# Row maxima of two score blocks in one VectorE instruction over two PSUM banks

### What is the reference?

```python
xq = jnp.einsum('btd,hrd->bthr', x, Q)
xk = jnp.einsum('bud,hrd->buhr', x, K)
scores = jnp.einsum('bthr,buhr->bthu', xq, xk) / sqrt(dim)
attn = jax.nn.softmax(scores, axis=3)
return jnp.einsum('bthu,bud,hde->bte', attn, x, VO)
...
x = x + _L0_attn_ref(xn, ...) + _L0_ffn_ref(xn, ...)
```

### Which lines change?

Both matmuls of a half now write their banks behind one wait, for the whole earlier half to have been read, and signal once, behind the second. VectorE takes the maxima of both banks with one instruction, which reads 128 x (2 x 512) and writes two columns of negmax, 32 apart. The counts of the semaphores are halved to match.

```diff
 def maxima(half):                       # VectorE
-    for j in range(half * 2, half * 2 + 2):
-        dve.wait_ge(m_made, s1.n * NT + j + 1)
-        if j == 0 and not s1.at_least(1):
-            dve.wait_ge(pad_ok, 9)
-        elif j == 0:
-            dve.wait_ge(row_ok, s1.n)
-        dve.tensor_reduce(negmax[:, j * 32:j * 32 + 1], M[j % 2], AX.X, ALU.max, negate=True).then_inc(max_ok, 1)
+    dve.wait_ge(m_made, s1.n * 2 + half + 1)
+    if half == 0 and not s1.at_least(1):
+        dve.wait_ge(pad_ok, 9)
+    elif half == 0:
+        dve.wait_ge(row_ok, s1.n)
+    dve.tensor_reduce(negmax[:, :].rearrange("p (j c) -> p j c", c=32)[:, half * 2:half * 2 + 2, 0],
+                      Mboth[:, :].rearrange("p (j t) -> p j t", j=2), AX.X, ALU.max, negate=True).then_inc(max_ok, 1)
...
-    dve.wait_ge(max_ok, s1.n * NT + NT)
+    dve.wait_ge(max_ok, s1.n * 2 + 2)
...
 def maxima(half):                       # TensorE
...
+    if s1.at_least(1) or half:
+        pe.wait_ge(max_ok, s1.n * 2 + half)
     for j in range(half * 2, half * 2 + 2):
-        if s1.at_least(1) or j > 1:
-            pe.wait_ge(max_ok, s1.n * NT + j - 1)
-        pe.matmul(M[j % 2], q_hh[s1.slot][:, j * P:(j + 1) * P],
-                  k_hl[s1.slot][:, :], start=True, stop=True).then_inc(m_made, 1)
+        last = pe.matmul(M[j % 2], q_hh[s1.slot][:, j * P:(j + 1) * P],
+                         k_hl[s1.slot][:, :], start=True, stop=True)
+    last.then_inc(m_made, 1)
...
-    pe.wait_ge(max_ok, NT * (before_experts + 1))
+    pe.wait_ge(max_ok, 2 * (before_experts + 1))
```

### What does the profiler show before the change?

The page is one execution under the profiler, slowest core; times in us unless marked ns, Lnnn a source line. Parts: engine busy times, 40 slices in busy tenths (PEclk is TensorE's granted clock), DMA queues, the critical chain, the costliest instruction groups (busy, mean ns, idle before and its releaser), DMA issues.

```text
span 549.4 us, 10539 instructions
## 1 busy us (share of the span) xinstructions
PE 521.5 (95%) x2633; PEld 433.8 (79%) x2633; DVE 465.3 (85%) x829; ACT 398.1 (72%) x682; POOL 93.8 (17%) x116
## 2 busy tenths in 40 slices
PE   3479999989999999999999999999999999999996
PEld 3367888868988888888888878888888878888884
DVE  5687989976647999999999998999999999999983
ACT  2576878862215888888888878888888878888885
POOL 6254870005214744000000020000000100000000
PEclk9698999999999999999999999999999999999999
DMA  9985875553545665555555555555555655555510
GB/s 247 212 239 146 223 173 129 125 125 107 155 129 136 174 179 134 134 134 124 129 129 132 123 151 125 130 134 129 125 124 130 171 123 125 125 130 134 115 55 23
DMA packets 62116, 76.71 MB, mean 140 GB/s; under 512 B 9152, under 2 KB 34512, under 8 KB 62096
## 3 DMA queue, kind: packets, MB, share of 16 engines
q1 hardware_dynamic: 56240, 67.79, 52.4%
q0 software_dynamic: 2176, 6.05, 3.6%
q10 hardware_dynamic: 3680, 2.63, 2.0%
HBM read 11.29 MB, written 4.72 MB: 29 GB/s over the span
## 4 chain that ended last, share of the span: by engine, by line
PE 87%; DVE 4%; ACT 3%; issue 2%; DMA 2%; SPq 1%; ACTq 1%; DVEq 0%
PE M L1027 10%; PE SC L1040 10%; PE OUT L1056 10%; PE OUT L1055 10%; PE OUT L1054 10%; PE SC L1041 10%; PE OUT L1082 9%; PE OUT L1106 2%; PE OUT L1105 2%; PE OUT L1107 2%; PE OUT L1171 2%; PE M L1171 2%; DVE negmax L840 1%; PE SC L1160 1%; DMA k_hl<-lo_made 1%
## 5 line engine op out<-in xcount | busy, mean ns | idle before, releaser
L686 ACT ACTIVATE probs<-SC 128x1024 f32<-128x1024 f32 x128 | 133.6, 1043 | 71.1 <-PE SC L1041 71.1
L848 DVE TENSOR_TENSOR p_lo<-probs,p_hi 128x1024 fp32r<-128x1024 f32 x128 | 156.7, 1225 | 26.2 <-ACT p_hi L695 25.9
L840 DVE TENSOR_REDUCE negmax<-M 128x1 f32<-128x512 f32 x256 | 164.2, 683 | 6.3 <-PE M L1027 2.6
L695 ACT ACTIVATE p_hi<-SC 128x1024 fp32r<-128x1024 f32 x128 | 134.7, 1052 | 0.1
L1040 PE MATMUL SC<-q_hh,k_hl 128*128 128x512 f32 x256 | 101.8, 398 | 1.8 <-DMA q_ml<-shift_rows 1.8
L1041 PE MATMUL SC<-q_ml,k_1h 128*128 128x512 f32 x256 | 101.0, 395 | 0.0
L1056 PE MATMUL OUT<-p_lo,xa_cur 128*128 128x512 f32 x252 | 100.5, 399 | 0.0
L1055 PE MATMUL OUT<-p_hi,xa_cur 128*128 128x512 f32 x252 | 100.4, 398 | 0.0
L1054 PE MATMUL OUT<-p_hi,xa_cur 128*128 128x512 f32 x252 | 100.3, 398 | 0.0
L1027 PE MATMUL M<-k_hl,q_hh 128*128 128x512 f32 x256 | 88.4, 424 | 10.1 <-DMA k_hl<-lo_made 6.7
L679 ACT ACTIVATE y_sb<-OUT,rden 128x128 f32<-128x128 f32 x256 | 80.6, 378 | 3.5 <-DVE rden L855 3.5
(11 more groups left out here) (168 smaller groups left out, 532.4 us busy)
## 6 DMA issues: line engine op xcount, KB each, us to landing
q_hh<-hi_made SPq DMA_DIRECT2D x124, 128.0 KB, 2.3
k_hl<-hi_made SPq DMA_DIRECT2D x62, 128.0 KB
k_hl<-lo_made SPq DMA_DIRECT2D x62, 128.0 KB
q_ml<-lo_made SPq DMA_DIRECT2D x62, 128.0 KB, 2.4
k_1h<-hi_made SPq DMA_DIRECT2D x62, 128.0 KB, 2.3
w_cur<-W SPq DMA_DIRECT2D x60, 128.0 KB
w_cur<-in_L_ffn_w SPq DMA_DIRECT2D x14, 256.0 KB, 2.9
xa_cur<-xa POOLq DMA_DIRECT2D x8, 256.0 KB, 3.3
```

Of the source, the lines that this page charges most:

```text
L686: act.activation(probs[half][:, :], SC[half][:, :], ACT.Exp, scale=SCALE)
L695: act.activation(p_hi[s.par][:, half * 2:half * 2 + 2, :].rearrange("p n t -> p (n t)"), SC[half][:, :], ACT.Exp, scale=SCALE).then_inc(p_ ...
L840: dve.tensor_reduce(negmax[:, j * 32:j * 32 + 1], M[j % 2], AX.X, ALU.max, negate=True).then_inc(max_ok, 1)
L848: dve.tensor_tensor(lo, probs[half][:, :], hi.bitcast(fp32), ALU.subtract).then_inc(p_lo_ok, 1)
```

### How fast was the old version?

| what | before |
|---|---|
| median of 3 runs | 550.92 us |
| the profiled execution: its own time, and its span | 551.19 us, 549.4 us |
| TensorE matmul busy | 521.5 us (95%) |
| VectorE busy | 465.3 us (85%) |
| ScalarE busy | 398.1 us (72%) |
| chain that ended last | PE 87%, DVE 4%, ACT 3%, issue 2%, DMA 2% |
| from 200 to 300 us: PE, DVE, ACT busy | 100.00, 92.06, 81.75 us |
| q_ml<-lo_made, issue to landing (median) | 2.4 us |

### What was predicted before the run?

TensorE was taken to bound the kernel, VectorE following closely. The second matmul comes 0.17 us later per step, half, 0.08 us, stays: 64 x 0.08 = 5 us, giving 556 us, range 551.5 to 562; slower 0.75.

### Did it help?

The kernel now needs 1.5% more time.

The kernel takes 558.75 us (median of 4 runs, 557.92 to 560.62) against 550.87 us before: a ratio of 1.0146, 95% interval 1.0119 to 1.0174, so 7.9 us slower. The profiled execution took 560.62 us with a span of 558.7 us. It is the slowest of the four, 1.9 us above the median, and its mean granted TensorE clock is 0.976 where the others have 0.983 or 0.984.

What follows compares the result with a forecast made beforehand.

Steps and rivals of the forecast that it cites:

- the handover of the banks: Between the halves of M: with one reduction both matmuls wait for its end, making the second 0.17 us later on TensorE's path.
- The saving: On VectorE: one reduction of 1024 columns takes 1.22 us, two of 512 take 1.28; saves 0.06 us twice a step.
- The cost per step: On TensorE's path, second half's M pair: second matmul 0.17 us later, of which half, 0.08 us per step, stays.
- The feedback: VectorE's first reduction hangs on the step before, so a longer step makes it earlier against TensorE; half the delay returns.
- two terms of the 0.17 us: Second half's M pair: reduction ends about 400.61, first matmul starts near 400.8; today's pair takes 0.71 us against 0.62 undisturbed.
- 0.09 us that the old handover cost: Second half's M pair before the change: takes 0.71 us against 0.62 undisturbed, its second matmul waiting for the second reduction.
- the forecast's way to a faster kernel: One reduction takes clearly less, say 1.10 us, ends before the VO product frees TensorE; 0.09 us vanish, 546 us; faster 0.13.
- The late shift row: Second reduction starts some 0.4 us later; transpose and shift's DMA land close to scores(0) near 406; a small wait may arise.
- The halves ahead of the first scores: Halves ahead of scores(0), at 405.52: free of added waiting, because their banks were read 3 us before.

### Why was the prediction right in its direction and where it was short?

**The main cause.** TensorE may now write neither bank of M before both have been read. Putting this one wait alone into the kernel, with VectorE's two reductions as they were, made it 1.36% slower (559.65 us against 552.08); the whole change made it 1.46% slower. Making VectorE alone wait for both blocks cost 0.28% and left the steady steps at 7.186 us. The prediction called the handover of the banks the cost, and for the steady steps that is shown: they grew in every kernel whose later heads have this wait ahead of the second half's pair, and in no other. That TensorE's wait alone and the whole change lose about the same is partly chance: in the profiled executions the wait alone lost 7.6 us between the first and the last addition to acc and 1.7 us in the opening, the whole change 4.3 and 4.6 us.

A page of the Trainium skill bears on why the wait must be there: "PSUM — Partial Sum Buffer", section "PSUM bank collisions raise a hardware error", says to guard PSUM with semaphores per bank and quadrant, as two engines must not touch the same one at once. By that rule two banks can be handed over one by one, as the kernel before does, and its trace agrees: its M pair starts at 400.55 us, while the two reductions of 399.39 us still run to 400.67.

**The saving.** The prediction put one reduction at 1.22 us against 1.28 us for two in a row; it measured 1.221. The page "VectorE: DVE Perf Modes" of the Trainium skill says in its section "The TRN2 errata — SBUF-src ops pay a fixed extra latency per instruction" that a large tile pays this latency once and many small ones pay it each, for operands in SBUF. No run here shows that for SBUF. Here the operand is in PSUM, and a saving is there, but small: one reduction lasts 0.683 us in the mean, and two in a row last 1.28 and not 1.37, so part of the fixed cost was hidden already. With the joint handover, two reductions instead of one made a step 7.292 us instead of 7.263, so the saving shows as 0.03 us of a step. In the whole time it does not show: the kernel with two reductions behind the joint handover was 1.35% slower than before, the one with a single reduction 1.46%, and the intervals overlap.

**The cost per step.** Forecast: 0.17 us later in TensorE's order, of which half, 0.08 us, stays. Measured: 7.190 to 7.263 us, 0.073 us. The feedback works as was said, in an uneven way. In one step the M pair is 0.11 us later behind the VO product. VectorE then need not wait for p_hi, its next reduction starts 0.46 us ahead of the VO product instead of 0.35, and in that step the pair loses nothing in its start.

That the size came out so near is partly luck, for two terms of the 0.17 us were wrong and went opposite ways. The prediction expected the first matmul near 0.2 us after the reduction's end; it starts 0.05 us after it. And it read the pair's 0.71 us, where the pair ahead of the first scores takes 0.62, as 0.09 us that the old handover cost and that would fall away; now the pair takes 0.73 us. The kernel before shows that the 0.09 us was no wait for a bank. Here the pair stands behind the VO product too and takes the same 0.71 us, though both banks had been read by 50.11 us:

```profile
48.85 1.26 DVE L840 TENSOR_REDUCE negmax<-M 128x1 f32<-128x512 f32 x2
...
49.77 1.05 PE L1082 MATMUL OUT<-VOp,o_sb 128*128 128x129 f32 x8
...
50.58 0.71 PE L1027 MATMUL M<-k_hl,q_hh 128*128 128x512 f32 x2
...
51.13 0.40 PE L1040 MATMUL SC<-q_hh,k_hl 128*128 128x512 f32 x1
```

From the VO product to the second scores there are 1.36 us here as in the steady steps. So the old handover cost TensorE nothing there, and the forecast's way to a faster kernel, which was to win back these 0.09 us per step, was not open. (64 times 0.09 us is 5.8 us, which would have given 545 us and not the 546 that it named.)

**What was mis-sized.** The sum took 64 equal steps at 0.08 us, 5 us in all, and had no term of its own for the opening. Between the first and the last addition to acc the steps lost 4.3 us; the rest was lost ahead of the first addition. With the change in the first four heads alone the kernel was 0.65% (3.7 us) slower, with the change in all the others alone 0.63%. The time came out 2.8 us above the forecast of 556 us, inside its range.

In the first three heads nothing but four scores lies between the two M pairs of a head, and in the first not even these, so there the single wait is open. From the program's first M pair to the fourth head's there were 26.04 us before and 30.65 us after in the profiled executions. Of the 4.6 us, 2.5 lie between the two pairs of the same head (7.45 us in the three heads before, 9.95 after), and 2.1 lie between a second pair and the next head's first one (18.59 and 20.70 us), where TensorE waits for no bank in either kernel. There its clock shows: matmuls of 512 columns took 0.63 us instead of 0.40 (granted clock 0.50 from 45.8 to 50.4 us, the 1.2 GHz of its two levels), and in the whole stretch there were 19 single ones of that kind against 7.

How the opening's loss divides in the other runs stays open, and so does why the whole change costs more there than either engine's wait by itself. The same stretch took 29.23 us with the change in the first four heads alone, 27.76 with TensorE's joint wait alone, 27.60 with VectorE's alone, and 27.53 with both waits and two reductions, in one profiled execution each. With the change in all later heads alone, so with the opening of the kernel before, it took 25.99 us, although 10 matmuls of it took 0.63 us.

**The late shift row.** The prediction allowed a small wait of the scores for the shift's DMA. In the steady steps there is none: with the second half alone changed, the steps kept their 7.190 us. In the opening the second head's scores waited 2.39 us for it there, and that kernel was 0.26% slower. Such a wait, of 1.25 to 2.39 us, stands in the openings of the five other kernels that had all or a part of the change in the first heads, and not in those of the kernel before and of the fully changed one.

**The halves ahead of the first scores** were called free, and they are: with TensorE's joint wait kept for those alone, the steady steps took the 7.190 us of before.

### What carries over to other kernels?

Before one instruction is made to read several buffers, ask what the producer does with the first of them while the second is still being read; if the producer bounds the kernel, merging the reads turns two buffers into one. A fixed cost saved on an engine with slack is worth at most what its busy rows show less what runs back to back hide already: here 0.06 us of 1.28, of which 0.03 us reached a step. Where the same code serves the opening and the steady steps, size both: here the steady steps lost 0.073 us each, and the change in the first four heads alone cost 3.7 us.

### What was not expected of the hardware?

In the opening of the changed kernel, TensorE's matmuls ran at the lower clock level for several microseconds behind a wait of 1.75 us (0.63 us each from 34.35 us on), and again from 42 up to 50 us. A wait of that length alone does not bring this: with the joint handover and two reductions, the matmuls behind a wait of 1.62 us (until 32.81 us) kept 0.40 us, and those behind the next wait, 1.70 us for the shift row, took 0.63. What makes the difference is not shown. The time goes with the clock: 27 runs of the kernel before on one chip lay between 549.53 and 555.48 us, with mean granted clocks from 0.991 to 0.975, and the quick runs tend to have the higher one (549.53 us at 0.989, 555.48 us at 0.978).

In the opening the shift row's DMA came late: issued at 34.58 us, it let the scores start only at 40.91 us in the kernel that has the change in the second half of each head alone. In a steady step of the kernel after it is issued at 403.38 us, and the scores that need it start at 406.47 us without a wait.
